# Feature splits and loads of layer 2 block by block, with SyncE further ahead, and the message table made in two halves

### What is the reference?

```python
# layer 1: message = einsum('eu,ev,uvw->ew', x[src], x[dst], W_tp), summed over the edges of src
out = zeros.at[row].add(einsum('eu,ev,uvw->ew', x[row], x[col], W_tp))
x = layernorm(x + out @ weight.T + bias)
# layer 2: a 16x16 matrix for each edge, made of its 16 features, times the node at its other end
bond_mats = (edge_attr @ kernel + bias).reshape(E, 16, 16)
msgs = einsum('eij,ej->ei', bond_mats, x[dst])
x = layernorm(x + segment_sum(msgs, src, 3125))
```

### What was edited?

In layer 2 each block's features have their own semaphore and are loaded, split and moved by themselves, the raw load six blocks ahead and the move into `est` three blocks ahead. Masks and table window are loaded three blocks ahead, and SyncE issues the kept one-hots of block b+1 during block b, with the other loads between them. The waits and the first loads move accordingly: three raw loads and the first kept one-hots are issued before the table is stored, the masks before the wait for the table's stores. The node groups are taken in two halves: the sum, the layer norm, the transposes, the table's matmuls and its two parts are done for groups 0 and 1 first, while the products of groups 2 and 3 are still being made. The matmul units of a half fill one PSUM bank each instead of two, and the table is stored by 5 DMAs for each half and part (one of 4, 4, 4, 4 and 1 rows) instead of 9 for each part. The bias is added to the nodes at the start of the kernel. Last, `kb` lies at the end of the one-hot buffer instead of its beginning.

```diff
@@ -492,20 +506,19 @@
                 sp.dma_start(ywin[3 * C + 2:NR, i, 0:WP, :], ywin[3 * C + 2:NR, 0, 0:WP, :]).then_inc(s_pats, 16)
             sp.wait_ge(s_ypad, 16)
-            def load_raw(j, u):
+            def load_raw(b, v, i):
                 z = L[1]
-                sp.wait_ge(z.e_low, u + 1)
-                sp.sem_inc(s_sp_waits, 1)
-                for i in range(U):
-                    sp.dma_start(raw[:, i, :],
-                                 edge_T.rearrange("c (b k n) -> b c k n", b=NB, k=FK)[bass.ds(j * U + i, 1), :, :, :]
-                                 .rearrange("o c k n -> (o c) k n")).then_inc(z.raw_in, 16)
-
-            def load_edges(n, i, v):
+                if v is not None:
+                    sp.wait_ge(z.e_low, v - 2)
+                    sp.sem_inc(s_sp_waits, 1)
+                sp.dma_start(raw[:, i, :], edge_T.rearrange("c (b k n) -> b c k n", b=NB, k=FK)[bass.ds(b, 1), :, :, :]
+                             .rearrange("o c k n -> (o c) k n")).then_inc(z.raw_in[i], 16)
+            def load_edges(v, i):
                 z = L[1]
-                sp.wait_ge(z.p_ready, n * NG + NG)
-                sp.sem_inc(s_sp_waits, 1)
-                sp.wait_ge(z.e_low, v + 2)
+                sp.wait_ge(z.p_ready, v * NG + NG)
+                sp.sem_inc(s_sp_waits, 1)
+                sp.wait_ge(z.e_low, v + 1)
                 sp.sem_inc(s_sp_waits, 1)
                 for at, part in ((0, 0), (C, 0), (2 * C + 2, 1)):
                     sp.dma_start(est[at:at + C, i, 0:BE].rearrange("c (k n) -> c k n", k=FK), eparts[:, part, i, :]
...
@@ -546,25 +559,35 @@
                 sp.sem_inc(s_sp_waits, 1)
                 sp.wait_ge(z.mask_out, r * 144 + 144)
                 sp.sem_inc(s_sp_waits, 1)
-                for i in range(2):
+                for i in range(U):
                     load_masks(i, r * NB + i, i)
+                sp.wait_ge(s_ytabh, 2 * len(STORES) * 16)
+                sp.wait_ge(s_ytabl, 2 * len(STORES) * 16)
+                for i in range(U):
                     load_table(i, i)
-            def step1(b, n, u, i, j, left):
-                z = L[1]
-                if i == 0:
-                    load_edges(n + 2, 2, u)
-                    load_raw(j + 1 if left >= U else 0, u + 1)
-                if i == 2:
-                    load_edges(n + 2, 1, u + 1)
-                if left >= 2:
-                    load_masks(b + 2, n + 2, (i + 2) % U)
-                    load_table(b + 2, (i + 2) % U)
+            def step1(b, n, i, left):
+                load_nodes(b + 2 if left >= 2 else 1 - left, n + 2, (i + 2) % U)
                 for k in range(NK):
-                    load_kept(b, n, k)
-                if i == 1:
-                    load_edges(n + 2, 0, u + 1)
-                load_nodes(b + 2 if left >= 2 else 1 - left, n + 2, (i + 2) % U)
+                    load_kept(b + 1 if left >= 1 else 0, n + 1, k)
+                    if k == 0 and left >= 3:
+                        load_masks(b + 3, n + 3, i)
+                        load_table(b + 3, i)
+                    if k == 1:
+                        load_edges(n + 3, i)
+                    if k == 2:
+                        load_raw(b + 6 if left >= 6 else 5 - left, n + 6, i)
+            def each_block1(r):
+                with sp.Fori(0, NJ - 2) as j:
+                    for i in range(U):
+                        step1(j * U + i, r * NB + j * U + i, i, NB)
+                for b in range((NJ - 2) * U, NB):
+                    step1(b, r * NB + b, b % U, NB - 1 - b)
             def move_offsets(count):
...
+                load_kept(0, 0, k)
             sp.wait_ge(s_yz, 1)
-            for u in range(C // 2 + 1):
-                row, rows = (2 * u, 2) if u < C // 2 else (2 * C, 1)
-                sp.wait_ge(s_yh, u + 1)
-                sp.dma_start(bass.AP(ytab_d.tensor, row * NTP * C, [[POS * C, NP], [NTP * C, rows], [1, POS * C]]),
-                             ytab[:, row:row + rows, :, :].rearrange("p k n c -> p k (n c)")).then_inc(s_ytabh, 16)
+            for h in range(2):
+                if h:
+                    for i in range(U):
+                        load_edges(i, i)
+                        load_raw(U + i, U + i, i)
+                for u, row, rows in STORES:
+                    sp.wait_ge(s_yh, h * UN + u + 1)
+                    to, what = table_rows(h, row, rows)
+                    sp.dma_start(to, what).then_inc(s_ytabh, 16)
+            sp.wait_ge(s_yp, 2 * UN)
+            for k in range(2, NK):
+                load_kept(0, 0, k)
             sp.wait_ge(s_ones, U * 16)
             sp.wait_ge(s_pats, 32)
-            sp.wait_ge(s_ytabh, (C // 2 + 1) * 16)
-            sp.wait_ge(s_ytabl, (C // 2 + 1) * 16)
             sp.wait_ge(s_ready1, 1)
-            over_passes(sp, L[1], first1, step1, last1)
             cnt = passes(sp, L[1])
-            sp.wait_ge(L[1].raw_in, cnt * (NJ * 48) + 48)
-            sp.sem_inc(s_sp_waits, 1)
+            with sp.Fori(0, cnt) as r:
+                first1(r)
+                each_block1(r)
+                last1(r)
+            for i in range(U):
+                sp.wait_ge(L[1].raw_in[i], cnt * (NJ * 16) + 32)
+                sp.sem_inc(s_sp_waits, 1)
...
@@ -678,11 +715,11 @@
             pool.wait_ge(s_loads, 1)
             nc.gpsimd.memset(ytab.rearrange("p k (g s) c -> p k g s c", s=9)[:, :, :, 0, :], 0.0).then_inc(s_yz, 1)
             pool.wait_ge(s_yz, 1)
-            for u in range(C // 2 + 1):
-                row, rows = (C + 2 * u, 2) if u < C // 2 else (2 * C + 1, 1)
-                pool.wait_ge(s_yl, u + 1)
-                nc.gpsimd.dma_start(bass.AP(ytab_d.tensor, row * NTP * C, [[POS * C, NP], [NTP * C, rows], [1, POS * C]]),
-                                    ytab[:, row:row + rows, :, :].rearrange("p k n c -> p k (n c)")).then_inc(s_ytabl, 16)
+            for h in range(2):
+                for u, row, rows in STORES:
+                    pool.wait_ge(s_yl, h * UN + u + 1)
+                    to, what = table_rows(h, row + (C if u < UN - 1 else 1), rows)
+                    nc.gpsimd.dma_start(to, what).then_inc(s_ytabl, 16)
             pool.wait_ge(s_ready1, 1)
             n = passes(pool, L[1])
             with pool.Fori(0, n) as r:
...
@@ -748,10 +785,10 @@
                 nc.scalar.activation(hoh[:, k, first:first + m, :], habs[:, c, 0:m, :], ACT.Relu, bias=1.0, scale=-1.0
                                      ).then_inc(z.hoh_act, 1)
-            def split_high(v):
+            def split_high(u, i):
                 z = L[1]
-                act.wait_ge(z.raw_in, v * 48 + 48)
-                nc.scalar.activation(eparts[:, 0, :, :], raw[:], ACT.Copy, scale=escf[0:FP, 0:1]).then_inc(z.e_high, 1)
+                act.wait_ge(z.raw_in[i], u * 16 + 16)
+                nc.scalar.activation(eparts[:, 0, i, :], raw[:, i, :], ACT.Copy, scale=escf[0:FP, 0:1]).then_inc(z.e_high, 1)
             def copy_half(q, g):
                 z, m = L[1], len(GROUP_TILES[g])
...
-            split_high(0)
-            act.wait_ge(s_var, 1)
-            nc.scalar.sqrt(st[:, 2, :], st[:, 1, :]).then_inc(s_std, 1)
-            act.wait_ge(s_xt, A)
-            nc.scalar.activation(xt[:, 0, :, :], ps[:, 7, 0:A * NP].rearrange("p (a n) -> p a n", a=A), ACT.Copy, scale=X1S
-                                 ).then_inc(s_xth, 1)
...
+                at = h * (S // 2)
+                act.wait_ge(s_var, h + 1)
+                nc.scalar.sqrt(st[:, 2, at:at + S // 2], st[:, 1, at:at + S // 2]).then_inc(s_std, 1)
+            roots(0)
+            for h in range(2):
+                act.wait_ge(s_xt, (h + 1) * AH)
+                nc.scalar.activation(xt[:, 0, h * AH:(h + 1) * AH, :],
+                                     ps[:, 7, h * 256:h * 256 + AH * NP].rearrange("p (a n) -> p a n", a=AH), ACT.Copy,
+                                     scale=X1S).then_inc(s_xth, 1)
+                for u in range(UN):
+                    if (h, u) == (0, 3):
+                        roots(1)
+                    act.wait_ge(s_yp, h * UN + u + 1)
+                    if u < UN - 1:
+                        nc.scalar.activation(ytab_nodes(h, 2 * u, 2), made(h, u), ACT.Copy, scale=YS).then_inc(s_yh, 1)
+                    else:
+                        nc.scalar.activation(ytab_nodes(h, 2 * C, 1), made(h, u), ACT.Copy, scale=bsc[0:NP, 0:1]
+                                             ).then_inc(s_yh, 1)
             def first1(r):
...
@@ -838,11 +885,12 @@
                     if k == 0:
                         highs(n, q + 1, 1)
-                    if i == 0 and k == 1:
-                        for e in range(U):
-                            act.wait_ge(L[1].edge_in[e], u * 48 + 48)
+                    if k == 1:
+                        u1, i1 = (u + 1 if i == U - 1 else u), (i + 1) % U
+                        act.wait_ge(L[1].edge_in[i1], u1 * 48 + 48)
                         act.sem_inc(s_act_waits, 1)
```

(210 more changed lines are left out.)

5 lines of the change are left out of this document (1 added, 4 removed).

### Where does the old version spend its time?

How to read it: one execution, slowest core, us unless ns; L and a number is a source line. 1 busy time by engine, 2 the same in 40 slices (tenths; PEclk the granted TensorE clock), 3 DMA queues, 4 the chain that set the end, 5 groups by cost and what they waited for, 6 DMA issues and landing times.

```text
span 866.9 us, 21216 instructions
## 1 busy us (share of the span) xinstructions
PE 729.8 (84%) x5172; PEld 433.4 (50%) x5173; DVE 733.1 (85%) x1672; ACT 680.4 (78%) x1141; POOL 30.3 (3%) x55
## 2 busy tenths in 40 slices
PE   4699999999999999933397899888898888998885
PEld 4465555555555555523254555455454544554552
DVE  6999999999999999875497877778696977887895
ACT  4499999999999999614487877778786877877782
POOL 2400000000000000103000000000000000000001
PEclk9999999999999999967599999899998999998999
DMA  4666766676677667416546555465646555454744
GB/s 124 202 208 233 247 229 230 235 242 233 223 242 241 227 225 242 128 30 179 140 114 179 148 156 146 130 163 146 171 128 178 154 153 154 136 161 128 185 122 143
DMA packets 97835, 152.88 MB, mean 176 GB/s; under 512 B 21016, under 2 KB 86749, under 8 KB 97810
## 3 DMA queue, kind: packets, MB, share of 16 engines
q1 hardware_dynamic: 95730, 146.92, 55.9%
q0 software_dynamic: 1840, 5.63, 2.2%
q10 hardware_dynamic: 240, 0.04, 0.0%
HBM read 93.33 MB, written 48.64 MB: 164 GB/s over the span
## 4 chain that ended last, share of the span: by engine, by line
PE 31%; DMA 9%; SPq 9%; issue 5%; DVE 5%; ACT 3%; ACTq 0%; DVEq 0%
PE ps L1318 24%; DMA hoh<-one_hots_kept 8%; PE ps L1307 5%; SPq L500 3%; SPq L511 2%; ACT habs L738 2%; PE ps L1380 1%; DVE vst L1147 1%; DVE yq L1151 1%; SPq L524 1%; SPq L522 1%; DMA message_parts<-reg 1%; SPq L518 1%; SPq L539 1%; SPq L532 0%
## 5 line engine op out<-in xcount | busy, mean ns | idle before, releaser
L1318 PE MATMUL ps<-hoh,vst 125*128 125x392 f16 x3300 | 597.1, 337 | 69.8 <-DMA hoh<-one_hots_kept 51.4
L1318 PEld LDWEIGHTS ps<-hoh,vst 125*128 125x128 f16 x3300 | 314.9, 100 | 322.1 <-DMA hoh<-one_hots_kept 60.3
L738 ACT ACTIVATE habs<-iota_hi,nodes 125x392 f32<-125x392 f16 x594 | 344.7, 637 | 3.0 <-DVE nodes L1036 2.3
L748 ACT ACTIVATE hoh<-habs 125x784 f16<-125x784 f32 (+1 forms) x330 | 264.3, 802 | 23.5 <-PE ps L1318 23.5
L1048 DVE TENSOR_SCALAR hoh<-iota_hi,nodes 125x392 f16<-125x392 f16 x726 | 195.6, 315 | 0.0
L1054 DVE TENSOR_TENSOR vst<-gparts,nodes 125x1280 f16<-125x1280 f16 x165 | 134.9, 818 | 0.0
L1054 DVE TENSOR_TENSOR vst<-mpart,nodes 125x1280 f16<-125x1280 f16 x165 | 134.9, 817 | 0.0
L1182 DVE TENSOR_TENSOR reg<-ps,reg 125x960 f32<-125x960 f32 x66 | 65.3, 989 | 76.3 <-ACT reg L761 74.7
L1307 PE MATMUL ps<-ywin,est 59*128 x825 | 75.9, 223 | 27.9 <-issue 27.8
L761 ACT COPY reg<-ps 125x960 f32<-125x960 f32 x66 | 53.7, 813 | 45.6 <-PE ps L1307 45.3
L1307 PEld LDWEIGHTS ps<-ywin,est 59*128 59x128 f16 x825 | 57.7, 94 | 57.6 <-issue 49.9
(11 more groups left out here) (181 smaller groups left out, 275.8 us busy)
## 6 DMA issues: line engine op xcount, KB each, us to landing
one_hots_kept<-hoh SPq DMA_DIRECT2D x165, 196.0 KB, 3.9
hoh<-one_hots_kept SPq DMA_DIRECT2D x165, 196.0 KB, 5.2
reg<-dst_scratch SPq DMA_DIRECT2D x35, 781.2 KB, 4.1
est<-eparts SPq DMA_DIRECT2D x105, 97.7 KB, 3.3
nodes<-nodes_kept SPq DMA_DIRECT2D x35, 212.5 KB, 3.4
raw<-in_edge_dram SPq DMA_DIRECT2D x36, 195.3 KB, 4.0
nodes_kept<-nodes SPq DMA_DIRECT2D x33, 212.5 KB, 4.3
efr<-in_edge_dram SPq DMA_DIRECT2D x35, 195.3 KB
```

The lines of the kernel that those rows point to most:

```text
L738: ins = nc.scalar.activation(habs[:, c, a, :], iota_hi[:], ACT.Abs, bias=hi8[:, i, t:t + 1], scale=-1.0)
L748: nc.scalar.activation(hoh[:, k, first:first + m, :], habs[:, c, 0:m, :], ACT.Relu, bias=1.0, scale=-1.0).then_inc(z.hoh_act, 1)
L1318: ins = nc.tensor.matmul(acc, vst[:, k, a, g, :], hoh[:, k, a, :], start=False, stop=False, skip_group_check=True)
```

### How long did it take before?

| | before |
|---|---|
| median of 3 runs | 870.74 us (868.21 to 872.77) |
| profiled execution, its own time | 868.6 us |
| its span | 866.9 us |
| PE busy | 729.8 us (84%) |
| DVE busy | 733.1 us (85%) |
| ACT busy | 680.4 us (78%) |
| mean granted TensorE clock | 0.946 |

### What was expected?

The prediction took TensorE in layer 2 to be bound by the reload of the kept one-hots. Its terms, 43 + 4 + 4 + 3 = 54 us saved, gave 817 us, range 801 to 838.

### Did it help?

Change in run time: -5.5%.

The changed kernel takes 820.22 us (median, 818.08 to 822.60) against 871.75 us (median, 868.21 to 873.57). The ratio is 0.945, with a 95% interval of 0.941 to 0.949. In the two profiled executions the span goes from 866.9 to 820.9 us, 46.0 us less.

What follows compares the result with a forecast made beforehand.

Steps and rivals of the forecast that it cites:

- TensorE's waits for the kept one-hots: Layer 2, 425 to 840 us: of 50.3 us TensorE waits for reloaded one-hots, 43 us taken back, 7 left for late landings.
- 11.4 us from two undisturbed blocks: Layer 2: two blocks in a row took 22.7 us with TensorE as the chain; blocks would run at 11.4 us each.
- the kept loads are now asked for a block ahead: Layer 2: each kept load asked for a block ahead, right behind the scatter freeing its chunk, so the waits mostly go.
- 3 us from building the message table in two halves: Between the layers: building the table by halves fills a stretch but adds small instructions; 3 us gained.
- a stretch of 12.54 us: Between the layers: the stretch in which DVE followed TensorE's products, which the table's halves would fill.
- 4 us from the kept loads: Between the layers: first kept loads, 9.78 us on the chain from 421.35, leave the path; partly covered, so 4 us.
- 4 us from SyncE's loads leaving the path between the layers: Between the layers: edge, raw and mask issues no longer stand between the table's stores and its loads; estimated 4 us.
- late landings in all blocks on one queue: Layer 2: 13 issues a block land kept loads some 2 us late in 33 blocks, 66 us; near 875 us; slower 0.03.

### Why was the prediction right, and which steps of it were off?

The forecast of 817 us (801 to 838) is met by 820.22 us, and its main reason holds; some of its steps do not, as follows.

1. **Right: the time comes from TensorE's waits for the kept one-hots.** The kept one-hots are the matrices of layer 1 that layer 2 loads back. The prediction took the 50.3 us that TensorE waits for them in layer 2 as the gain and expected 7 us to stay. Over the whole span the waits fell from 51.4 to 9.2 us, and layer 2 from its first scatter to its last from 425.9 to 380.6 us, 45.3 us against the 43 forecast (41.1 us of it TensorE's idle time). It ran 11.5 us a block, where the prediction had 11.4 us from two undisturbed blocks. The main cause of the result is this: SyncE, which issues in order, had put long piles of other loads ahead of the kept loads, and TensorE waited for the kept loads behind them. In every third block the pile was 3 edge moves, 3 raw loads, masks and table window: 494.50 to 503.59 us in one block, then 6.68 us on the DMA.

   The prediction saw only this pile. The trace of before has a second one, one block earlier: twice 3 edge moves with the node load between them, then masks and table window, 483.27 to 490.84 us. Behind it TensorE waited 2.35 us, up to 496.60, and behind the pile with the raw loads 1.51 us, up to 510.31. The 22 waits take turns between the two piles: 11 of them, 20.7 us in all, come behind the one without raw loads, and 11, 30.7 us, behind the one with them. After the change each block has one set of edge moves and one raw load, set between its kept loads.

2. **Wrong in its wording: that the kept loads are now asked for a block ahead.** A block's one-hots are in five chunks, and the load of a chunk waits in both kernels for the scatter of the same chunk in the block before; the new code only counts the loaded block as b+1. What changed is what stands between that moment and the issue. The prediction also left out the second half of the cause. With only SyncE's order changed, the other loads set between the kept loads, and features still split in threes, the kept waits went (2.8 and 0.5 us) and the kernel took 889.3 us and, with the features issued earlier, 857.6 us against 867.5 to 869 us: ScalarE then waited 59.3 and 37.8 us for the features of three blocks to be moved and loaded. In the slower of these two TensorE was idle as long as before in layer 2 (52.6 against 54.6 us) and busy 26 us longer at a granted clock of 0.90 instead of 0.95. With features block by block and the kept loads behind all others in the block, the kernel took 827.9 us. So the split with its longer lead (raw loads six blocks ahead, the others three) is worth the larger part, some 41 us, and mixing the issues on top some 8 us. What the split and the lead are worth each was not measured: the kernel that took 827.9 us has both, and the table's halves too. In threes either the kept loads or the features come late in the two orders tried. ScalarE's pieces are 0.80 us instead of 1.85 us, and it waits 0.4 us instead of 4.4 us for raw loads.

3. **Wrong: 3 us from building the message table in two halves.** The halves cost 2.6 us up to the first scatter in the traces, which the whole time does not resolve: with the table made whole, and layer 2 as after, the kernel took 818.6 us. The prediction wanted to fill a stretch of 12.54 us. That stretch (from 384.34 us) was TensorE's own work, the table's matmuls one behind the other, and had no gap to fill; its idle time lay ahead of it, 14.0 us for the layer norm's result. The step also left TensorE's clock out. In the halves TensorE is active for a few microseconds and waits 4 us between, and its granted clock is 0.60 in the units (a mix of 1.2 and 2.4 GHz); before, the units of 12 matmuls followed one another and ran at 0.99 to 1.00 from 388 us on. A unit of half the size takes 1.34 us and one of full size took 1.3 us, so twice as many units take nearly twice as long. With matmuls of zeros in the gaps the clock is 1.00, a unit takes 0.73 us and the table is ready 3.9 us sooner.

   The Trainium skill, "TensorE: Matmul & The Clock Gate", Part 1, says that half rate is the default and that activity releases it; this trace agrees, with 0.60 granted without the zeros and 1.00 with them.

4. **Mis-sized: 4 us from the kept loads and 4 us from SyncE's loads leaving the path between the layers.** From the table's last part to the first message matmul it is 1.2 us less (19.4 to 18.2 us), and from there to the first scatter 2.4 us less (11.8 to 9.4 us), 3.6 us for the 8 forecast. The table's last store landed 8.38 us after its issue, as before (8.16 us), the window's load stayed on the chain with 5.56 us, and behind it the first block's messages go through TensorE, ScalarE and VectorE in turn. Before, TensorE stood idle only 3.16 us for the first kept load, because this work ran beside the 9.78 us that the load took; now it waits 0.80 us for VectorE in its place. And nine edge moves with three raw loads went to a new place, ahead of the second half's stores (390.98 to 399.81 us). Together with the 3.4 us by which the table came later, the stage between the layers gave 0.2 us instead of 11 us.

5. **The rival, late landings in all blocks on one queue, did not come about.** It held that many issues on one in-order queue would land each kept load some 2 us late, for 66 us in all. The kept loads land in 5.7 us (median, 5.2 us before), with the DMA share at 0.68 instead of 0.55. Those on the chain of waits do land later, 8.11 and 7.57 us against 5.23 and 6.68 us before, but they are asked for early enough: the waits that are left are short (9.2 us in 14 waits). The Trainium skill, "DMA: Bandwidth & Descriptors", Rules for kernel authors, advises to issue a DMA early and wait on it late; these runs agree (51.4 against 9.2 us of waits), but show that with one queue in order "early" for one load is late for the next.

In sum the forecast had 2 us too little in layer 2's blocks and 11 us too much between the layers, 54 us against the 46.0 us between the profiled spans. The medians are 51.5 us apart, since the profiled execution of the changed kernel was the slowest of its four (822.60 us) and that of before nearly the fastest (868.6 us). That the median came within 3.2 us of the forecast owes something to this spread.

### What carries over to other kernels?

Where one engine issues all loads in order, look at every long run of issues ahead of the load that the bottleneck waits for, and compare it with the slack of that load, not the average. If work is batched (here features of three blocks), moving its loads out of the way can only move the wait to the engine that does the batch, as in both orders tried here; here the batch had to become smaller first, and mixing the issues came on top. A stage cut in two may lose on TensorE's clock what it wins by overlap: read the granted clock of the stretch and the time of a unit before and after. Before filling a stretch, look whether its engine idles in it.

### What did the runs show of the hardware?

- Halving a unit (6 instead of 12 matmuls of 256 columns) left its time at 1.34 us against 1.3 us, because the granted clock was 0.60 instead of 1.00. Eleven and nine matmuls of zeros in the gaps of some 4 us brought it back to 1.00.
- Where TensorE stalled in layer 2, its clock was lower too, and not by the idle time alone. From the first scatter to the last the granted clock was 0.99 with 13.5 us idle, 0.95 with 54.6 us and 0.90 with 52.6 us (the kernel before with its issues mixed); the 3300 scatter matmuls of both layers were busy 581.8, 597.1 and 614.3 us.
